# Four small loads for each load of x, with three more warm-up products, one load on another queue, and another order on ScalarE

### What is the reference?

```python
# block 0: grouped convolution (9 taps, 4 groups) + a bias from cond, then an int8-quantised product
y = conv(x, L0_cond_weight, groups=4, pad=4) + (cond @ c_weight.T)[:, :, None] + fside[None, :, None]
a_scale = max|y| over a row / 127;  y_q = round(y / a_scale)
w_scale = max|W0| over a row / 127; w_q = round(W0 / w_scale)
x = x + (y_q @ w_q.T) * (a_scale * w_scale)
# block 1: per-batch mixing of the 32 channels, weights from an MLP on cond, then a +-1 product
att = softmax(MLP(cond));  z = einsum('boi,bih->boh', att . mix_w, x) + (att @ mix_b)[:, :, None]
x = x + scale * (z @ (2 * kernel - 1))
```

### What was edited?

Each load of `x` into `xs` (256 KB) becomes four, one for each of the tile's four batches, 64 KB whose 32 rows follow each other in DRAM; the counts that the waits look for grow by four. The unshifted load of tile 1 is issued by SyncE and no longer by ScalarE. The second group of warm-up products has six and not three. ScalarE's work around tile 4 stands in another order: the copy of the turned tile 2 and both bias copies come ahead of the high part of tile 0.

```diff
--- before.py
+++ after.py
@@ -53,7 +53,7 @@
     NX = 2
     NX1 = 6
     NH = 3
-    WARM = (11, 3, 2)
+    WARM = (11, 6, 2)
     assert D == P and CH * SH == C and NR == 4 and MS * SH == TAPS + 1 and NT == 16 and NQ == 4
 
     x_rows = x.rearrange("b c l -> (b c) l")
@@ -194,8 +194,9 @@
         def load_shift(eng, t, s):
 
             q, h = t // 2 % 2, t % 2
-            eng.dma_start(xs[64 * h + s:64 * (h + 1):SH, slot(t), q, :, PAD - s:PAD - s + L],
-                          x[NB * t:NB * (t + 1)].rearrange("b c l -> c b l")).then_inc(x_in[slot(t)][q][h], 16)
+            for b in range(NB):
+                eng.dma_start(xs[64 * h + s:64 * (h + 1):SH, slot(t), q, b, PAD - s:PAD - s + L], x[NB * t + b])\
+                   .then_inc(x_in[slot(t)][q][h], 16)
 
         block = ctx.enter_context(nc.Block())
 
@@ -226,11 +227,12 @@
             sp.wait_ge(pads_set, 2)
             load_x(0, 0)
             load_x(0, 1)
-            sp.wait_ge(x_in[0][0][0], 32)
+            load_x(1, 0)
+            sp.wait_ge(x_in[0][0][0], 2 * 16 * NB)
             load_q(0)
             load_q(1)
             load_q(2)
-            sp.wait_ge(x_in[0][0][1], 32)
+            sp.wait_ge(x_in[0][0][1], 2 * 16 * NB)
             load_q(3)
             load_x(2, 0)
             sp.wait_ge(q_in[0], 16)
@@ -242,10 +244,10 @@
             sp.wait_ge(q_in[3], 16)
             load_rows(0)
             sp.dma_start(sign_raw[:], ffn1_w.rearrange("(a p) f -> p a f", p=P)).then_inc(sign_in, 16)
-            sp.wait_ge(x_in[0][1][0], 32)
+            sp.wait_ge(x_in[0][1][0], 2 * 16 * NB)
             load_x(4, 0)
             load_x(4, 1)
-            sp.wait_ge(x_in[0][1][1], 32)
+            sp.wait_ge(x_in[0][1][1], 2 * 16 * NB)
             load_rows(1)
             sp.dma_start(scale_col[:], ffn1_scale.partition_broadcast(P)).then_inc(scale_in, 16)
             load_x(5, 0)
@@ -253,18 +255,18 @@
             load_x(5, 1)
             sp.wait_ge(sign_in, 16)
             load_rows(2)
-            sp.wait_ge(x_in[1][0][0], 32)
+            sp.wait_ge(x_in[1][0][0], 2 * 16 * NB)
             load_rows(3)
             load_x(6, 0)
-            sp.wait_ge(x_in[1][0][1], 32)
+            sp.wait_ge(x_in[1][0][1], 2 * 16 * NB)
             load_x(6, 1)
             load_x(7, 0)
             sp.wait_ge(xr_in[2], 16)
             load_x(7, 1)
-            sp.wait_ge(x_in[1][1][0], 32)
+            sp.wait_ge(x_in[1][1][0], 2 * 16 * NB)
             load_x(8, 0)
             load_x(8, 1)
-            sp.wait_ge(x_in[1][1][1], 32)
+            sp.wait_ge(x_in[1][1][1], 2 * 16 * NB)
             load_x(9, 0)
             load_x(9, 1)
             for t in range(4, NT + 5):
@@ -351,7 +353,7 @@
 
                 for q in qs:
                     for h in range(2):
-                        pe.wait_ge(x_in[n % NX][q][h], 32 * (n // NX + 1))
+                        pe.wait_ge(x_in[n % NX][q][h], 2 * 16 * NB * (n // NX + 1))
                 need(pe, y_ready, 2 * (4 * n + 2 * qs[0]))
 
             def conv_step(n, qs, m):
@@ -722,7 +724,6 @@
             act.dma_start(cond_w_raw[:], cond_w).then_inc(cond_w_in, 16)
             act.dma_start(w1_sb[:], w1).then_inc(w1_in, 16)
             act.wait_ge(pads_set, 2)
-            load_shift(act, 1, 0)
             load_shift(act, 1, 1)
             act.wait_ge(consts_set, 3)
             act.activation(table_col[:, 0:1], half_col[:], ACT.Gelu).then_inc(gelu_table, 1)
@@ -790,8 +791,16 @@
             convolved(3, 0)
             convolved(3, 1)
             spread_bias(0)
+            convolved(4, 0)
             spread_bias(1)
-            for t in range(4, NT + 5):
+            convolved(4, 1)
+            quantised(2)
+            spread_bias(2)
+            high_part(0)
+            convolved(5, 0)
+            convolved(5, 1)
+            spread_bias(3)
+            for t in range(5, NT + 5):
                 if t % 2 == 0:
                     if 0 <= t - 4 < NT:
                         high_part(t - 4)
@@ -801,14 +810,10 @@
                     quantised(t - 2)
                 if t % 2 != 0 and 0 <= t - 4 < NT:
                     high_part(t - 4)
-                if t == 4:
-                    spread_bias(2)
                 if t % 2 == 0 and t < NT:
                     convolved(t, 1)
                     convolved(t + 1, 0)
                     convolved(t + 1, 1)
-                if t == 4:
-                    spread_bias(3)
 
         @block.gpsimd
         def _(pool):
```

### Where does the old version spend its time?

One profiled execution on the slowest core, in us unless ns is written; L12 is line 12 of the kernel. 1 busy time (PEld: TensorE's weight loads), 2 busy tenths in 40 slices (PEclk: granted clock), 3 DMA queues, 4 the chain that ended last, 5 costly groups with the idle time before them and its releaser, 6 DMA issues.

```text
span 125.8 us, 4308 instructions
## 1 busy us (share of the span) xinstructions
PE 115.4 (92%) x1756; PEld 78.0 (62%) x1756; DVE 74.6 (59%) x189; ACT 41.7 (33%) x81; POOL 70.4 (56%) x102
## 2 busy tenths in 40 slices
PE   4977999999894989999999999999999999699991
PEld 1243745763463666777877776877777685477890
DVE  6260089752983656059819873983788179264532
ACT  0402309044605550264063226404440822412220
POOL 6970024838776149606771883488077506975740
PEclk9996557869999599999999999999999999999999
DMA  1999997994899962908494942504041341220124
GB/s 41 216 201 327 215 230 179 228 232 108 219 233 233 228 128 94 242 16 251 87 291 137 237 108 74 167 5 167 17 160 62 110 110 63 78 83 23 61 89 167
DMA packets 11379, 18.60 MB, mean 148 GB/s; under 512 B 1625, under 2 KB 2777, under 8 KB 11361
## 3 DMA queue, kind: packets, MB, share of 16 engines
q1 hardware_dynamic: 10368, 17.58, 53.0%
q10 hardware_dynamic: 704, 0.70, 2.9%
q0 software_dynamic: 288, 0.06, 0.4%
HBM read 14.12 MB, written 4.19 MB: 146 GB/s over the span
## 4 chain that ended last, share of the span: by engine, by line
PE 77%; DVE 6%; DMA 5%; issue 3%; ACTq 3%; ACT 2%; POOL 2%; POOLq 0%; DVEq 0%
PE ps L360 20%; PE ps L403 12%; PE ps L395 11%; PE ps L406 11%; PE ps L388 11%; DMA xs<-in_x_dram 5%; PE ps L380 3%; DVE q_max L553 2%; PE ps L337 2%; DVE mix L598 1%; PE ps L320 1%; ACT xq L765 1%; PE ps L452 1%; PE ps L450 1%; POOL x L871 1%
## 5 line engine op out<-in xcount | busy, mean ns | idle before, releaser
L871 POOL TENSOR_TENSOR x<-xr,delta 128x512 f32<-128x512 f32 x16 | 18.7, 1166 | 28.4 <-DVE delta L635 27.8
L360 PE MATMUL ps<-xs,conv_st 32*32 32x256 f32 x1280 | 30.9, 428 | 1.6 <-DMA xs<-in_x_dram 1.5
L877 POOL TENSOR_TENSOR z_lo<-z,z_hi 128x512 fp32r<-128x512 f32 x16 | 20.4, 1278 | 5.7 <-ACT z_hi L771 4.9
L360 PEld LDWEIGHTS ps<-xs,conv_st 32*32 32x32 f32 x1280 | 17.3, 107 | 8.5 <-issue 3.0
L605 DVE TENSOR_REDUCE row_max<-ysb 128x2 f32<-128x512 f32 x16 | 10.8, 679 | 17.6 <-ACT ysb L759 17.5
L771 ACT ACTIVATE z_hi<-z 128x512 fp32r<-128x512 f32 x16 | 10.1, 631 | 32.5 <-DVE z L643 32.5
L388 PE MATMUL ps<-wq,xq 128*128 128x512 f16 x64 | 17.4, 396 | 2.3 <-ACT xq L765 1.8
L395 PEld LDWEIGHTS ps<-mix,x 128*128 128x128 f32 x128 | 17.5, 200 | 3.0 <-POOL x L871 0.6
L395 PE MATMUL ps<-mix,x 128*128 128x128 f32 x128 | 17.9, 285 | 0.1
L403 PE MATMUL ps<-sign,z_hi 128*128 128x512 f32 x60 | 17.6, 416 | 0.4 <-ACT aggb_bc L752 0.4
L858 POOL TENSOR_SCALAR rounded<-ysb,c_inv 128x256 f32<-128x256 f32 x32 | 14.7, 477 | 2.7 <-DVE c_inv L621 2.7
(11 more groups left out here) (108 smaller groups left out, 99.5 us busy)
## 6 DMA issues: line engine op xcount, KB each, us to landing
xs<-in_x_dram SPq DMA_DIRECT2D x30, 256.0 KB, 4.8
xr<-in_x_dram SPq DMA_DIRECT2D x16, 256.0 KB, 3.6
out_dram<-res SPq DMA_DIRECT2D x15, 256.0 KB, 2.0
q_raw<-in_L_ffn_weight_dram SPq DMA_DIRECT2D x4, 256.0 KB, 3.9
xs<-in_x_dram ACTq DMA_DIRECT2D x2, 256.0 KB, 5.5
sign_raw<-in_L_ffn_kernel_dram SPq DMA_DIRECT2D x1, 256.0 KB, 9.3
out_dram<-res SPq DMA_DIRECT2D x2, 128.0 KB, 1.8
w_sb<-in_L_cond_W_dram ACTq DMA_DIRECT2D x2, 64.0 KB, 4.5
```

The lines of the kernel that those rows point to most:

```text
L360: mm = pe.matmul(Y[r][C * j:C * (j + 1), HL * qs[0]:HL * (qs[-1] + 1)], conv_st[C * r:C * (r + 1), m].rearrange("k o p -> k (o p)"), xs[C ...
L871: nc.gpsimd.tensor_tensor(x1[:, t % NX1, :], xr[:, t % 4, :], delta[:, t % 2, :], ALU.add)\
L877: nc.gpsimd.tensor_tensor(z_lo[:, t % NH, :], z[:, t % 2, :], z_hi[:, t % NH, :].bitcast(F32), ALU.subtract)\
```

### How fast was the old version?

| | |
|---|---|
| time, median of 2 runs | 129.51 us (127.91 to 131.11) |
| the profiled execution: time, span | 127.93 us, 125.8 us |
| mean granted TensorE clock | 0.932 |
| busy share PE, DVE, ACT, POOL | 92%, 59%, 33%, 56% |
| DMA | 18.60 MB, mean 148 GB/s |
| chain that ended last, by engine | PE 77%, DVE 6%, DMA 5%, issue 3%, ACTq 3%, ACT 2%, POOL 2% |

### What happened to the run time?

The kernel now needs 10.0% more time.

The changed kernel takes 140.25 us (median of 11 runs, 139.10 to 142.66) against 128.69 us for the kernel before (median of 10, 126.19 to 131.79): a ratio of 1.1004, 95% interval 1.0937 to 1.1071. It is 10% slower; the forecast was 123.7 us. (In some runs the granted clock is lower and the time 1 to 3% longer; the ratios leave these runs out, so they can differ from the quotient of two medians.)

What follows compares the result with a forecast made beforehand. The prediction took TensorE as busy without a gap past about 48 us, so only two earlier stalls could shrink: 127.9 - 3.0 (ScalarE's order) - 1.2 (start) = 123.7 us, range 120.8 to 127.8.

Steps and rivals of the forecast that it cites:

- A plain issue costs 0.35 us, so four cost 1.4 and a load 0.8 more: SyncE's queue: a load of x costs 0.62 us, a plain one 0.35; four plain ones 1.4, 0.8 more for each load.
- Past 48 us TensorE is busy without a gap and later issues fit in SyncE's idle time, so only the first 48 us count: After about 48 us: nothing shortens TensorE's gapless work and SyncE's idle time takes the extra issues; only the first 48 us change.
- The first convolution's extra issues cost 2 us, made up by the transfer landing in pieces: First convolution's loads of x: extra issues cost about 2 us, offset by the transfer landing in pieces.
- The landing of tiles 2 and 3 can hardly move because the DMA engines are 0.95 busy: First convolution's second part: loads complete at 20.56, it begins at 22.47, so at most 1.9 us is to be had.
- Six warm-up products and the moved load close the gap before the first convolution and give 1.2 us: Start, clock 0.52 from 10 to 20 us: three more warm-up products and x load off ScalarE's queue gain 1.2 us.
- ScalarE's new order gives 3.0 us: Third tile's quantised product: earlier copy removes 1.4 us of the 1.80 us wait and 1.6 us of slower clock, 3.0 us.
- The strongest way to the other side: Small issues cost 0.6 us each, tiles 2 to 5 land 2 to 4 us late, about 131 us; slower had chance 0.09.

### Why was the prediction wrong?

The main cause: SyncE's time to issue. Each load of x became four issues, and an issue into every second partition takes SyncE about 0.59 us (0.64 with the gap), whatever it carries. The 124 of them on SyncE are about 79 us of a span of 138 us. The chain that ended last runs through SyncE's queue almost from the start to 60.38 us and returns to it later, 43% of the span in all, and the row loads and stores in its line went out late. Three runs show it. Whole loads with three 16-byte issues behind each took 141.93 us, 1.0985 times the kernel before, where the split has 1.1004. The same with those issues made cheaper, 0.42 us, took 129.47 us (1.0114). Two pieces for each load in place of four took 126.04 us (0.9826).

Step by step, as the forecast had it:

- *A plain issue costs 0.35 us, so four cost 1.4 and a load 0.8 more.* This is the step that failed. The price of a piece was taken from a row load into 128 consecutive partitions, and from one near the cheapest of them (0.33 us; their median is 0.43). A piece has one batch and not four, but it keeps the whole load's step of two partitions, and it cost nearly the same: 0.594 us, so that four with their gaps are 2.5 us, 1.9 us more for each load and not 0.8. That the step of two makes the price was shown on 16-byte issues (0.595 us with it, 0.423 without).
- *Past 48 us TensorE is busy without a gap and later issues fit in SyncE's idle time, so only the first 48 us count.* False at the true price. In the steady loop a tile needs eight pieces, a row load and a store: 8 x 0.64 + 0.6 + 0.6 = 6.3 us, and 6.46 us were measured from one row load to the next, where TensorE needed 5.7 for a tile (11.36 us for a pair). Before the loop, 32 pieces in a row took 23.16 us, so the row load of tile 4 went out at 60.38 us and not at 36.51; GpSimd's sum waited 7.52 us for it. Against the kernel with the three other changes alone, the convolution of tiles 4 and 5 began 3.0 us later and that of tiles 14 and 15 13.1 us later: most of the loss arose in the part that the forecast had left out.
- *The first convolution's extra issues cost 2 us, made up by the transfer landing in pieces.* Not as told: TensorE waits for all pieces of a tile, so nothing is won by the first of them. Its loads were complete about 0.3 us later (10.43 us for 10.10), so little was lost either.
- *The landing of tiles 2 and 3 can hardly move because the DMA engines are 0.95 busy.* It moved: with 12 pieces issued by 8.8 us and 16 more until 22.3, the DMA share from 10 to 20 us fell to 0.60, the last piece left later than the whole loads had landed (21.70 us for 20.56), and the second part of the first convolution began at 24.27 us and not at 22.47. The limit had changed from bytes to issues.
- *Six warm-up products and the moved load close the gap before the first convolution and give 1.2 us.* Not seen. With the split taken out, the gap stayed: the six products were done at 8.35 us, TensorE waited 1.75 us for x (1.47 before), and the granted clock was 0.58 from 10 to 20 us (0.52 before) and 0.56 from 20 to 30 us (0.80 before). The convolution of tiles 4 and 5 began 1.3 us later, in a trace that is the slowest of four runs, so the size of this is uncertain. With the split, no wait stood before the first convolution products (10.96 us) and the clock from 10 to 20 us was 1.00; it was 0.56 in the next 10 us, in which TensorE waited 2.71 us for x. Which of the two changes does what was not tried.
- *ScalarE's new order gives 3.0 us.* Right. Without the split the stretch from the convolution of tiles 4 and 5 to the last product of tile 0 took 9.06 us and not 12.14; the wait before the third tile's quantised product fell from 1.80 to 0.35 us, and the products behind it ran at full clock. The three changes alone took 125.09 us, 2.1% less than before; the split turned that into a loss.
- *The strongest way to the other side: issues of 0.6 us, tiles 2 to 5 late by 2 to 4 us and row loads behind them, ends at 131 us.* The mechanism, its price and the delay at the start (3.0 us) were what happened; the time was 9 us too low, since it counted no ceiling on each tile (the 10 us that came after). With the row loads issued by ScalarE and not by SyncE the split kernel took 134.49 us. That also took 12 issues from SyncE and gave ScalarE a new wait, so how the loss divides between late row loads and late pieces of x stays open.

The Trainium skill, DMA: Bandwidth & Descriptors, section "Issuing engines are not separate DMA queues", says that issuing from several engines only saves the time to initiate a transfer, "which is usually small relative to the DMA itself". One piece bears that out here (0.59 us to issue, 2.6 to land); their sum doesn't, since issues stand in line while landings overlap. The same page of the Trainium skill, section "Rules for kernel authors", advises to join many small transfers into one large one, and the times agree: 125.09 us for one transfer, 140.25 for four.

### What carries over to other kernels?

Before a load is split, multiply the number of issues by the price of an issue of that very form (here 0.64 us with its gap), add what else stands in that queue, and hold it against the time that the bottleneck needs for a tile: under it the split is nearly free (two pieces: 126.04 us), over it the whole excess is paid on every tile. Take the price from the same destination pattern, not from a plain load in the same queue. What suffers first may be another transfer that stands behind the pieces in the same program: look at when it is issued, not at how fast it lands.

### What was not expected of the hardware?

The time to issue didn't depend on the size: 595 ns for 16 bytes in each of 32 partitions, 594 for 2 KB, 602 to 619 for whole loads into 32 partitions of 8 KB. It depended on the partitions written: every second one 595 ns, 32 that follow each other 423 ns, with everything else the same. This was tried on the 16-byte issues alone. An issue right behind those of x took longer as well: a row load 0.58 us there and 0.43 in most other places, and the first piece behind a row load took 0.47. So part of the price of an issue seems to show in the length of the next one; no run tried that by itself.
